# Layer 2 without a loop, GpSimd making half of each product with C, and five kept blocks a group

## What was changed

Layer 2's groups are all written out by Python, on every engine, and every wait there is on a constant. The product with C is split by halves of the channels: GpSimd makes half 0 and VectorE half 1, for every item outside the last two groups of items, and the stores, loads and sums wait for both. GpSimd copies the item's last state right after its half product, and not after the sum. `KEEP` goes from 4 to 3: steps 2, 5, 8, 11 and 14 are raw, with the store of each five steps later, and layer 1's addition of x moves one step earlier.

```diff
--- before.py
+++ after.py
@@ -52,14 +52,15 @@
 PARAMS = 14
 QUAD = 4
 PARTS = 3
-POOL_ITEM = 1
 RATES = 4
 BANK = 512
 LN_EXP = "natural_log_exp_and_others"
-KEEP = 4
+KEEP = 3
 KEPT = 2
+OUT = 5
 KEPT_STEPS = tuple(range(KEPT, K, KEEP))
 RAWS = len(KEPT_STEPS)
+STAGED = (len(KEPT_STEPS[0::2]), len(KEPT_STEPS[1::2]))
 
 
 def raw(g, k):
@@ -302,16 +303,18 @@
                     fetch_rows(g - 1)
                 if k == ROWS_AT + 2:
                     keep_rows(g - 1)
-                if k in (KEPT + 5, KEPT + 9, KEPT + 13):
-                    keep_raw(g, (k - KEPT - 5) // KEEP)
-                if k == KEPT + 1 and not (isinstance(g, int) and g == 1):
-                    keep_raw(g - 1, RAWS - 1)
+                if k - OUT in KEPT_STEPS:
+                    keep_raw(g, (k - OUT) // KEEP)
+                if K + k - OUT in KEPT_STEPS and not (isinstance(g, int) and g == 1):
+                    keep_raw(g - 1, (K + k - OUT) // KEEP)
 
         group(1)
         with sp.Fori(2, G) as g:
             group(g)
         fetch_rows(G - 1)
-        keep_raw(G - 1, RAWS - 1)
+        for step in KEPT_STEPS:
+            if step + OUT >= K:
+                keep_raw(G - 1, step // KEEP)
 
     def keep_last_rows(sp):
         sp.wait_ge(x1_ready, G)
@@ -479,7 +482,7 @@
             c, n = K * g + k, raw_no(g, k)
             q = k // KEEP
 
-            dve.wait_ge(raw_kept[q % 2], 16 * (RAWS // 2 * (g - 1) + q // 2 + 1))
+            dve.wait_ge(raw_kept[q % 2], 16 * (STAGED[q % 2] * (g - 1) + q // 2 + 1))
             for s in range(2):
                 dve.wait_ge(turned, 2 * c + s + 1)
                 nc.vector.tensor_copy(stage[:, q % 2, s * 2 * BANK:(s + 1) * 2 * BANK], slot_of(g, k, s)
@@ -493,7 +496,7 @@
 
         def mask_ahead(g, k):
 
-            ahead = k + 1 if k % KEEP != KEPT - 1 else k + 2
+            ahead = k + 1 if k + 1 not in KEPT_STEPS else k + 2
             if ahead < K:
                 mask(g, ahead)
             elif not (isinstance(g, int) and g == G - 1):
@@ -551,7 +554,7 @@
                     mask_raw(g, k)
                 else:
                     mask_ahead(g, k)
-                if k == LAG + 4:
+                if k == LAG + 3:
                     add_x(g - 1)
 
         with dve.Fori(1, G - 1) as g:
@@ -794,13 +797,9 @@
 
         return bc_sb[:, k // QUAD % 2, part, k % QUAD:k % QUAD + 1, :].to_broadcast([P, H, GR])
 
-    def by_pool(k):
-
-        return k % QUAD == POOL_ITEM
-
-    def products(g, k):
-
-        return (K - K // QUAD) * (g - 2) + k - (k + QUAD - 1 - POOL_ITEM) // QUAD
+    def half_row(k):
+
+        return bc_sb[:, k // QUAD % 2, 1, k % QUAD, :]
 
     def loaded(g, k):
 
@@ -872,14 +871,9 @@
 
     A_OWN = 8
 
-    def walk(body, eng):
-
-        for g in range(3):
-            body(g, g % 2)
-        with eng.Fori(3, G - 1, 2) as g:
-            body(g, 1)
-            body(g + 1, 0)
-        for g in range(G - 1, G + 3):
+    def walk(body):
+
+        for g in range(G + 3):
             body(g, g % 2)
 
     def product_in(g):
@@ -905,7 +899,8 @@
             if tail(g) and (g > G or quad > 1):
                 after(sp, tail_ready, K * (g - G) + QUAD * (quad - 1))
             else:
-                after(sp, hc_ready, products(g, QUAD * (quad - 1)))
+                after(sp, hc_ready, K * (g - 2) + QUAD * (quad - 1))
+                after(sp, pool_hc, K * (g - 2) + QUAD * (quad - 1))
             for part in range(2):
                 rows = bc_rows[par, S * part + QUAD * quad:S * part + QUAD * (quad + 1), :]
                 sp.dma_start(bc_sb[:, quad % 2, part], rows.rearrange("(o k) t -> o k t", o=1
@@ -933,8 +928,8 @@
                         sp.dma_start(adj_slot[:, k % SLOTS], adj_v[g, :, :, c * CW:(c + 1) * CW]
                                      ).then_inc(adj_here[k % SLOTS], 16)
                 if isinstance(g, int) and (g, k) == (0, K // 2):
-                    for kept_all in (done["raw_kept0"], done["raw_kept1"]):
-                        sp.wait_ge(kept_all, 16 * ((G - 1) * RAWS // 2 + 1))
+                    for n, kept_all in enumerate((done["raw_kept0"], done["raw_kept1"])):
+                        sp.wait_ge(kept_all, 16 * ((G - 1) * STAGED[n] + 1))
                 if k == 0 and items_in(g):
                     sp.wait_ge(bc_stored, 16 * (g - 1))
                     sp.sem_inc(bc_settled, 1)
@@ -961,7 +956,7 @@
                     after(sp, og_kept, 16 * (g - 2))
                     sp.dma_start(og[:, :, :], out_v[g - 2]).then_inc(x1g_here, 16)
 
-        walk(body, sp)
+        walk(body)
         sp.wait_ge(og_kept, 16 * G)
 
     def gpsimd(pool):
@@ -969,19 +964,22 @@
 
             m = K * (g - 2) + k
             v = y[:, par]
-            if by_pool(k):
-                pool.wait_ge(scanned, H * (m + 1))
-                pool.wait_ge(*loaded(g, k))
-                after(pool, y_added, m - 1)
-                nc.gpsimd.tensor_tensor(hc[:, k % 2], hs[:, k % 2], row_of(k, 1), ALU.mult).then_inc(pool_hc, 1)
-                pool.wait_ge(pool_hc, K // QUAD * (g - 2) + k // QUAD + 1)
-            else:
-                pool.wait_ge(hc_ready, products(g, k) + 1)
+            pool.wait_ge(hc_ready, m + 1)
+            pool.wait_ge(pool_hc, m + 1)
             if k:
                 pool.wait_ge(y_added, m)
             else:
                 pool.wait_ge(y_start, H * (g - 1))
             nc.gpsimd.tensor_tensor(v, v, hc[:, k % 2], ALU.add).then_inc(y_added, 1)
+
+        def weigh_half(g, k):
+
+            m = K * (g - 2) + k
+            pool.wait_ge(scanned, H * m + 1)
+            pool.wait_ge(*loaded(g, k))
+            after(pool, y_added, m - 1)
+            nc.gpsimd.tensor_tensor(hc[:, k % 2, 0], hs[:, k % 2, 0], half_row(k), ALU.mult).then_inc(pool_hc, 1)
+            pool.wait_ge(scanned, H * (m + 1))
             nc.gpsimd.tensor_copy(state[:, k, :], hs[:, k % 2, :, GR - 1]).then_inc(state_kept, 1)
 
         def tail_item(g, k):
@@ -1015,6 +1013,8 @@
                     add_item(g, par, k - 1)
                 if k == 0 and items_in(g - 1) and not tail(g - 1):
                     add_item(g - 1, 1 - par, K - 1)
+                if items_in(g) and not tail(g):
+                    weigh_half(g, k)
                 if items_in(g) and tail(g):
                     tail_item(g, k)
                 if k == 0 and final_in(g) and not tail(g - 1):
@@ -1034,7 +1034,7 @@
 
         ones3 = one[:, 0:1].rearrange("p (a b) -> p a b", a=1).to_broadcast([P, H, HIST])
         pool.wait_ge(params, 16 * PARAMS)
-        walk(body, pool)
+        walk(body)
 
     def scalar(act):
         act.wait_ge(params, 16 * PARAMS)
@@ -1174,7 +1174,7 @@
                 if k + 1 == K and items_in(g + 1):
                     rates(g + 1, 1 - par, 0)
 
-        walk(body, act)
+        walk(body)
 
     def vector(dve):
         chain = Chain(dve, v_own)
@@ -1269,8 +1269,8 @@
             last_g, last_k = (g, k - 2) if k > 1 else (g - 1, K + k - 2)
             if tail(last_g):
                 dve.wait_ge(tail_ready, K * (last_g - G) + last_k + 1)
-            elif not by_pool(last_k) and items_in(last_g):
-                dve.wait_ge(hc_ready, products(last_g, last_k) + 1)
+            elif items_in(last_g):
+                dve.wait_ge(hc_ready, m - 1)
             dve.wait_ge(dbu_ready, m + 1)
             for h in range(H):
                 dve.wait_ge(da_ready, H * m + h + 1)
@@ -1283,7 +1283,7 @@
             b = k % 2
             dve.wait_ge(scanned, H * (m + 1))
             after(dve, y_added, m - 1)
-            nc.vector.tensor_tensor(hc[:, b], hs[:, b], row_of(k, 1), ALU.mult).then_inc(hc_ready, 1)
+            nc.vector.tensor_tensor(hc[:, b, 1], hs[:, b, 1], half_row(k), ALU.mult).then_inc(hc_ready, 1)
 
         def body(g, par):
             for k in range(K):
@@ -1310,10 +1310,10 @@
                     feed(g + 1, 0)
                 if prep_in(g) and k + 1 < K:
                     prep(g, par, k + 1, False)
-                if items_in(g) and not tail(g) and not by_pool(k):
+                if items_in(g) and not tail(g):
                     weigh(g, par, k)
 
-        walk(body, dve)
+        walk(body)
 
     def tensor(pe):
         pe.wait_ge(params, 16 * PARAMS)
@@ -1445,7 +1445,7 @@
                     if b == 1 and k == FINAL_AT and final_in(g):
                         final(g, par)
 
-        walk(body, pe)
+        walk(body)
 
     return sync, gpsimd, scalar, vector, tensor
```

## The program it belongs to

```python
h = relu(layernorm(x))
w = where(adj < 1, exp(-(1/adj - 1)**2 / (2 * 0.5**2)), 0)
x = x + w @ (h @ W + B)                          # layer 1
h = relu(layernorm(x))
g = relu(adj @ h @ gcn_w + gcn_b)
g = layernorm(g) * ln_g + ln_b
xc, z = split(g @ w_in)                          # 256 channels each
u = silu(causal_conv4(xc) + conv_b)
dt_raw, B, C = split(u @ w_xp)                   # 8, 16, 16 columns
dt = softplus(dt_raw @ w_dt + b_dt)
state[t] = exp(dt[t] * A) * state[t-1] + dt[t] * B[t] * u[t]   # 256 channels x 16 states
y = sum_over_states(state * C) + u * D_skip
x = x + (y * silu(z)) @ w_out                    # layer 2
```

## Baseline

| | before |
|---|---|
| median of 3 runs (lowest to highest) | 3120.11 us (3119.95 to 3122.58) |
| profiled execution, its own time | 3117.83 us |
| span of its trace | 3116.0 us |
| TensorE busy | 2930.3 us (94%) |
| VectorE busy | 2738.0 us (88%) |
| ScalarE busy | 2454.6 us (79%) |
| GpSimd busy | 1287.1 us (41%) |
| mean DMA rate | 243 GB/s |

### One profiled run, no edit

How to read it: one execution, slowest core, us unless ns; L and a number is a source line. 1 busy time by engine, 2 the same in 40 slices (tenths; PEclk the granted TensorE clock), 3 DMA queues, 4 the chain that set the end, 5 groups by cost and what they waited for, 6 DMA issues and landing times.

```text
span 3116.0 us, 40378 instructions
## 1 busy us (share of the span) xinstructions
PE 2930.3 (94%) x12480; PEld 1693.9 (54%) x12480; DVE 2738.0 (88%) x2221; ACT 2454.6 (79%) x2784; POOL 1287.1 (41%) x928
## 2 busy tenths in 40 slices
PE   4999999999999999999999999999999999999865
PEld 4755555555555555555655555555555555555422
DVE  7999999999999999997018999999999999999988
ACT  5899999999999999998447676776666776666652
POOL 2422212222212222222004666665666666566655
PEclk6999999999999999999999999999999999999988
DMA  7487778887787788786658787778777687787522
GB/s 230 154 251 239 240 235 260 240 246 246 242 248 237 230 255 248 237 250 194 196 187 311 269 297 258 278 281 292 270 278 276 252 293 287 274 290 271 212 101 78
DMA packets 315196, 758.30 MB, mean 243 GB/s; under 512 B 14921, under 2 KB 49234, under 8 KB 283346
## 3 DMA queue, kind: packets, MB, share of 16 engines
q1 hardware_dynamic: 315090, 757.20, 73.0%
HBM read 684.79 MB, written 72.35 MB: 243 GB/s over the span
## 4 chain that ended last, share of the span: by engine, by line
ACT 32%; PE 28%; issue 22%; DVE 12%; DMA 1%; POOL 1%; SPq 1%; ACTq 1%; DVEq 1%; POOLq 0%
PE ps_layer L1349 15%; ACT edge L411 10%; ACT edge L405 10%; PE ps_layer L1329 6%; DVE hs L1277 5%; ACT edge L392 5%; ACT edge L399 4%; PE ps_layer L622 2%; DMA adj_slot<-in_adj_dram 1%; ACT whole L1165 1%; DVE conv L1218 1%; PE ps_layer L1394 1%; DVE ps_layer L1262 1%; PE ps_layer L610 1%; PE ps_layer L1386 1%
## 5 line engine op out<-in xcount | busy, mean ns | idle before, releaser
L622 PE MATMUL ps_layer<-edge,msg 128*128 128x512 f32 x2048 | 920.2, 592 | 1.4 <-DVE msg L468 1.4
L984 POOL TENSOR_TENSOR y<-y,hc 128x1024 f32<-128x1024 f32 x224 | 528.8, 2361 | 503.4 <-DVE hc L1286 494.5
L1349 PE MATMUL ps_layer<-whole,h 128*128 128x512 f32 x1568 | 724.0, 594 | 0.0
L1165 ACT ACTIVATE whole<-ps_layer 128x512 f32<-128x512 f32 x784 | 424.5, 593 | 346.4 <-PE ps_layer L1329 344.4
L505 DVE SCALAR_TENSOR_TENSOR edge<-edge 128x2048 f32<-128x2048 f32 x256 | 601.0, 2348 | 75.4 <-ACT edge L411 73.8
L1277 DVE TENSOR_TENSOR_SCAN hs<-da,state,ps_layer 128x512 f32<-128x512 f32 x512 | 626.5, 1265 | 28.7 <-ACT da L1148 9.0
L610 PEld LDWEIGHTS ps_layer<-ident,adj_slot 128*128 128x128 f32 x4096 | 462.0, 143 | 241.5 <-ACT edge L405 130.7
L610 PE MATMUL ps_layer<-ident,adj_slot 128*128 128x128 f32 x4096 | 520.4, 280 | 73.3 <-DVE adj_slot L475 44.6
L622 PEld LDWEIGHTS ps_layer<-edge,msg 128*128 128x128 f32 x2048 | 369.7, 190 | 372.2 <-issue 370.4
L392 ACT ACTIVATE edge<-edge 128x2048 f32<-128x2048 f32 x256 | 493.3, 1927 | 1.2 <-DVE edge L505 1.1
L411 ACT ACTIVATE edge<-edge 128x2048 f32<-128x2048 f32 x256 | 491.0, 1918 | 2.0
(11 more groups left out here) (114 smaller groups left out, 2314.8 us busy)
## 6 DMA issues: line engine op xcount, KB each, us to landing
adj_slot<-in_adj_dram SPq DMA_DIRECT2D x452, 1024.0 KB, 7.3
bc_sb<-bc_rows SPq DMA_DIRECT2D x128, 1024.0 KB, 7.0
rows_turned<-stage SPq DMA_DIRECT2D x60, 1024.0 KB, 9.0
adj_slot<-rows_turned SPq DMA_DIRECT2D x60, 1024.0 KB, 4.9
x_both<-in_x_dram SPq DMA_DIRECT2D x16, 256.0 KB, 8.2
out_dram<-x_both SPq DMA_DIRECT2D x16, 256.0 KB, 2.5
og<-out_dram SPq DMA_DIRECT2D x16, 256.0 KB, 6.2
out_dram<-og SPq DMA_DIRECT2D x16, 256.0 KB, 7.6
```

Source lines behind the costliest of these rows:

```text
L622: ins = nc.tensor.matmul(acc, msg[:, j, :], edge[:, k % EDGES, b * GR:(b + 1) * GR], start=(j == 0), stop=(j == N // P - 1))
L984: nc.gpsimd.tensor_tensor(v, v, hc[:, k % 2], ALU.add).then_inc(y_added, 1)
L1165: nc.scalar.activation(whole[:, k % 2, b, :], bank(b % 2), ACT.Identity).then_inc(kept, 1)
L1349: ins = nc.tensor.matmul(acc, h2[:, c * JB + b, :], rows, start=first, stop=last)
```

## Measured

The edit saved 1.7% of the run time.

The changed kernel takes 3064.26 us (median of 4 runs, 3062.24 to 3066.54) against 3120.03 us of the kernel before on the same chip: 0.9825 of its time, 95% interval 0.9813 to 0.9837, or 55.8 us less. The span of the profiled execution went from 3116.0 to 3060.5 us.

What follows compares the result with a forecast made beforehand. In layer 2 TensorE and VectorE were both taken as bounding, with TensorE's saving booked as the gain; ScalarE fills layer 1. 3120 - 30 (layer 2) - 6 (loop) + 4 (layer 1) = 3088 us, range 3058 to 3114.

Steps and rivals of the forecast that it cites:

- The gain of layer 2 is what TensorE saves, about 30 us; VectorE, relieved too, only has to stay out of its way.: Layer 2: with TensorE (97.0% busy) and VectorE (94.2%) both relieved, nearly all of TensorE's 32 us is gained, say 30.
- The fifth kept block is worth 2.1 us of TensorE's time a group, 32 us in all, and nearly all of it shows.: Layer 2: a fifth kept block spares TensorE 16 transposes, 2.1 us a group, 32 us over 15 groups.
- The split saves VectorE 4.8 us a group.: Layer 2: VectorE drops twelve whole products of 1.28 us for sixteen halves of 0.66 us, 4.8 us a group less.
- Writing out the loop is worth 6 us.: Layer 2: gaps at the loop's turns, five of up to 5.0 us before the decay factors, go; 6 us booked.
- Layer 1 pays 4 us.: Layer 1: two more VectorE copies of 1.21 us a group mostly fit its free time; 0.3 us a group booked.
- GpSimd has room for the longer work.: Layer 2: GpSimd, 62% busy, takes 9.7 us more a group; its sum stays under the group's length.
- The strongest way to the other side: VectorE's bursts stretch layer 1 by 36 us, GpSimd's halves hold layer 2's gain to 6 us: 3150 us; slower 0.09.

## Review

### Why the prediction was right on the side and short on the size

The main cause of the 55.8 us is that VectorE's own sequence set the length of layer 2's groups, and the split of the product with C shortened it. With the loop written out and nothing else, groups last 92.1 us and VectorE never waits for another engine; with the product split as well they last 89.0 us, and the kernel went from 3112.1 to 3072.5 us, 39.7 of the 55.8 us. In the changed kernel both parts together, split and five kept blocks, bring the group to 87.8 us; layer 2 is 68.3 us shorter and layer 1 12.6 us longer.

The prediction was 3088 us with a range of 3058 to 3114 us; measured were 3064.3 us. It forecast 32 us and 55.8 came: 36 us off layer 2 where 68.3 came, and 4 us on layer 1 where 12.6 came. The side was owed to relieving both engines, as the prediction asked; that the time fell inside the range is in part luck, since it came by another sum than the prediction's, and two of its sizes erred in opposite directions. Step by step:

- **The gain of layer 2 is what TensorE saves, about 30 us; VectorE, relieved too, only has to stay out of its way.** This step failed. The prediction saw that both engines had to be relieved, and then booked TensorE's saving, as if TensorE's own work filled the group of 92 us. It fills 89.0 us; VectorE's fills 92.1 us. The busy shares, 97.0% against 94.2%, misled: with the loop written out VectorE is 95.7% busy while it waits for no other engine, since the gaps between its own instructions belong to its sequence, and TensorE, where it sets the group, shows 99.6 to 99.9%. The runs give each engine its own length of a group:

| kernel, loop written out | group | what sets it |
|---|---|---|
| whole products, 4 kept blocks | 92.1 us | VectorE |
| whole products, 5 kept blocks | 92.0 us | VectorE |
| halves, 4 kept blocks | 89.0 us | TensorE |
| halves, 5 kept blocks (the change) | 87.8 us | VectorE |
| VectorE's half cut to 64 columns, 5 kept blocks | 86.7 us | TensorE |

- **The fifth kept block is worth 2.1 us of TensorE's time a group, 32 us in all, and nearly all of it shows.** The size for TensorE was right: its floor fell from 89.0 to 86.7 us, 2.3 us. What shows of it depends on VectorE: with the loop written out, 0.1 us a group with whole products, 1.2 us with halves. Alone, in the loop, it took 14.1 us off layer 2, where it let the turns of the loop be absorbed down to VectorE's 92 us, and put 12.3 us on layer 1: 3118.7 against 3118.2 us. Added last, it was worth some 8 us (3072.5 to 3064.3 us, measured in two sets of runs).
- **The split saves VectorE 4.8 us a group.** The unit was 0.78 us, not 0.66: sixteen halves cost 12.4 us a group, twelve whole products of 1.38 us (in the kernel with only the loop written out) 16.5 us, so 4.1 us are saved. VectorE got 0.8 us more from a wait that went: with whole products, GpSimd made every fourth product, and VectorE's next scan, right behind its own input product, then waited about 0.2 us for it (31 times, 6.3 us in 700); with a half between them it never waits. Against this, one preparation step rose from 1.2 to 2.3 us. That is 3.8 of the 4.3 us between 92.1 and 87.8 us. The prediction had the saving and did not book it as time.
- **Writing out the loop is worth 6 us.** Alone it is: 3118.2 to 3112.1 us. In the changed kernel it is worth far more: with the loop put back there the kernel took 3086.2 us, 22.0 us more. A turn of the loop holds up ScalarE by 4 to 5 us. In the kernel before, TensorE's own group is 3 us shorter than VectorE's 92.1, and the delay was mostly won back: counted by VectorE's own once-a-group product `sz`, a turn made a group 1.2 to 2.4 us longer. With five kept blocks and whole products the difference is over 5 us, and the turns cost nothing (3118.7 us with the loop, 3120.9 us without). In the changed kernel it is 1.1 us (87.8 against 86.7), and by the same mark the groups with a turn last 91.1 to 92.6 us. I had read the gaps and not asked whether they were paid. (That test kernel also started GpSimd's half a little later, so 22 us is the most the loop is worth.)
- **Layer 1 pays 4 us.** The side was right and the size too small: 12.6 us, 0.84 us a group. The fifth kept block is the cause: made alone on the kernel before, it lengthened layer 1 by 12.3 us. The two copies did not simply fit into VectorE's free time. Between 500 and 1400 us, TensorE's idle time for ScalarE's logarithms rose from 19.8 to 28.4 us, and ScalarE's wait for VectorE's mask of the raw blocks from 0.2 us, once, to 5.9 us, ten times 0.6. They point the right way; that ScalarE's wait causes TensorE's is only argued, no run tests it.
- **GpSimd has room for the longer work.** It had: between 1700 and 2800 us VectorE waited for it nowhere. It has a price that the prediction left out, told in the last section.

The strongest way to the other side that the prediction named, VectorE's bursts stretching layer 1 by 2.4 us a group, came about to a third. Its other half, GpSimd's halves holding up the scans, did not come: between 1700 and 2800 us VectorE's scans waited for nothing.

### What to carry to other kernels

Where two engines are both over 90% busy, the busy share did not say which of them sets the pace; the list of waits did. The engine that waited for no other was the one, though it was only 95.7% busy, and with the loop written out a relief of the other alone was worth 0.1 us a group. The reliefs of the two did not simply add: the split alone was worth 3.1 us a group, the fifth kept block alone 0.1 us, and both together 4.3 us. A fixed delay such as a loop's turn grew in price as the slack between the two engines went. My estimate of such a gain would now be how far the longer of the two own lengths of a group falls (here from 92.1 to 87.8 us), not the work removed from either.

### What the runs showed of the hardware

VectorE and GpSimd held each other up, and the profile shows that as longer instructions, not as waits. The timeline of the changed kernel, VectorE and then GpSimd:

```profile
2438.05 1.14 DVE L1286 TENSOR_TENSOR hc<-hs,bc_sb 128x512 f32<-128x512 f32 x1
2439.11 2.44 DVE L1277 TENSOR_TENSOR_SCAN hs<-da,state,ps_layer 128x512 f32<-128x512 f32 x2
2441.68 1.23 DVE L1262 TENSOR_TENSOR ps_layer<-ps_layer,bc_sb 128x1024 f32<-128x1024 f32 x1
2442.82 2.33 DVE L1242 SCALAR_TENSOR_TENSOR sig<-xc,sig 128x1024 f32<-128x1024 f32 x1
...
2436.27 2.36 POOL L973 TENSOR_TENSOR y<-y,hc 128x1024 f32<-128x1024 f32 x1
2438.60 1.72 POOL L981 TENSOR_TENSOR hc<-hs,bc_sb 128x512 f32<-128x512 f32 x1
2440.26 0.18 POOL L983 COPY state<-hs 128x2 f32<-128x2 f32 x1
2440.45 2.38 POOL L973 TENSOR_TENSOR y<-y,hc 128x1024 f32<-128x1024 f32 x1
2442.78 1.29 POOL L981 TENSOR_TENSOR hc<-hs,bc_sb 128x512 f32<-128x512 f32 x1
2443.99 1.20 POOL L983 COPY state<-hs 128x2 f32<-128x2 f32 x1
```

VectorE's half product begins at 2438.05 us under GpSimd's sum, which ends at 2438.63; it takes 1.14 us where the median is 0.69 us, roughly as if it had stood still until then. GpSimd's half, begun at 2438.60, then takes 1.72 us instead of about 1.28. At 2442.82 us the step `sig` meets GpSimd's half (to 2444.07) and takes 2.33 us, and GpSimd's copy of two columns takes 1.20 us instead of 0.18 and ends at 2445.19, with `sig` at 2445.15. The scans and the input product, which have an operand in PSUM, ran at 1.22 us each and 1.23 us under GpSimd's 2.38 us sum. The Trainium skill, "SBUF — State Buffer", section "Who interferes with whom", states that VectorE and GpSimd share one pair of SBUF ports under an exclusive lock, that a VectorE instruction with two SBUF inputs contends with a GpSimd instruction that reads SBUF, and that the order of issue decides who blocks. It also states that a VectorE instruction with at most one SBUF input does not contend, outside the modes that use two ports. The trace agrees in the four stretched instructions above (1.14, 1.72, 2.33 and 1.20 us) and in the scans and the input product, which kept their length. The price here: 0.777 us in the mean against 0.69 us in the median for each half product, and 1.1 us a group for `sig`.

In the kernel before, a turn of the hardware loop showed as up to 5.0 us of ScalarE's time with no releaser, five times between 1900 and 2800 us, and its group, counted by the activation that takes out layer 2's product, lasted 94.9 to 95.7 us where the straight line's lasts 92.1 us. The Trainium skill, "Runtime: NRT & Kernel Launch", section "Instruction fetch mechanics", states that a taken branch out of the fetched window makes the engine wait for a fetch by DMA. No run here shows the fetch itself.

TensorE pays twice for a turn: it stands still, and its granted clock falls for some microseconds after. Around one turn of the kernel before, windows and then TensorE's timeline:

```profile
2480.00:2485.00 5.00, 1.31 (x9) 0.86 (x8) 3.92 (x4) 1.71 (x3) 2.31 (x3) 0.97 0.94 353
2485.00:2490.00 5.00, 4.84 (x14) 2.66 (x15) 3.40 (x3) 3.24 (x7) 4.23 (x4) 0.69 0.01 3
```

```profile
2485.16 3.43 PE L1349 MATMUL ps_layer<-adj_slot,h 128*128 128x512 f32 x4 [3.84 <-ACT at L1059]
...
2489.30 1.88 PE L1349 MATMUL ps_layer<-adj_slot,h 128*128 128x512 f32 x4
```

TensorE waited 3.84 us for ScalarE; then the granted clock was 0.69 of full speed in the mean of 5 us, and four multiplications took 3.43 us that take 1.88 us a little later. Behind another turn it was 0.50 from 2670 to 2675 us, the lower of its two levels (1.2 of 2.4 GHz), after 5 us in which TensorE had been busy 1.85 us. All five turns between 1900 and 2700 us show such a fall, in the kernel before and in the changed kernel with the loop put back; in 5 us windows from 1700 to 2800 us the kernels without the loop show none below 0.98. So part of what a turn costs TensorE is clock; my estimate from the two rows above is about 1.5 us at this turn.
